# Four transformer layers in one kernel: weight splits, key rotation and expert selection moved or rewritten

## What was changed

Of the four pieces of the item `w_qkv2`, the split moves from the last two steps of the first wide stage into the first four tiles of the mix that follows it, on ACT and on DVE. In the routers the selection of the two experts, four operations over all tiles, becomes two fused operations for each tile, sixteen in all, with one link of the chain fewer (hence 19 for 21 and 21 for 23). In the narrow stages the query projection is cut two and two chunks instead of one and three, the pieces of several weight items are split at other steps, GpSimd adds the rotated keys at `g == 6` instead of `g == 5`, and ACT takes the high part of the output at `g == 3` instead of `g == 4`.

```diff
@@ -36,7 +36,7 @@
 UNITS = B * G
 FIRST = 6
 CHAINS = UNITS + 4
-ROUTED2 = 21
+ROUTED2 = 19
 WSCALE = 64.0
 UNSCALE = 1.0 / WSCALE
 QKV = DC * (HPG * P) + DC * 2 * P
@@ -113,7 +113,7 @@
 
 SCORES_AT = {2: (0, 1), 3: (2, 3), 4: (4, 5), 5: (6,), 6: (7,)}
 FIRST_SCORES_AT = {2: (0, 1), 3: (2, 3), 4: (4, 5), 5: (6, 7)}
-PROJ_Q_AT = {0: (0,), 1: (1, 2, 3)}
+PROJ_Q_AT = {0: (0, 1), 1: (2, 3)}
 PROJ_KV_AT = {5: (0,), 6: (1, 2, 3)}
 OUT_PROJ_AT = {6: (0,), 7: (1, 2, 3)}
 
@@ -134,7 +134,7 @@
 
     items = ((NUMBER["w_out0", 0], NUMBER["w_ffn0", 0]) if n == 0 else
              (NUMBER["w_out2", 0], NUMBER["w_ffn2", 0], NUMBER["w_ffn2", 1]))
-    for k, at in zip(items, ((-3, -2, -1, 0), (23, 24, 31, 32)) if n == 0 else ((-3, -2, 0, 1), (22, 25, 26, 29), (47, 49, 59, 61))):
+    for k, at in zip(items, ((-3, -2, 0, 1), (24, 25, 26, 27)) if n == 0 else ((-3, -2, 0, 1), (24, 25, 26, 27), (58, 59, 60, 61))):
         if j in at:
             return [(k, at.index(j))]
     return []
@@ -176,8 +176,6 @@
         return [(k, p), (k, p + 1)]
     if n == 1 and s == -1:
         return [(NUMBER[qkv, 1], 0), (NUMBER[qkv, 1], 1)]
-    if n == 0 and s >= UNITS - 2:
-        return [(NUMBER["w_qkv2", 0], 2 * (s - UNITS + 2)), (NUMBER["w_qkv2", 0], 2 * (s - UNITS + 2) + 1)] if s < UNITS else []
     g, p = divmod(s + 1 + n, B)
     if s >= -1 and p < PIECES and g <= 7:
         return [(NUMBER[qkv, g + 1] if g < 7 else NUMBER["w_ffn1", 0] if n == 0 else NUMBER["w_ffn3a", 0], p)]
@@ -691,7 +689,7 @@
                         q_lo(p)
                     if g == 5 and f < B:
                         max_lo(n, f)
-                    if rope and g == 5 and p < B:
+                    if rope and g == 6 and p < B:
                         roped_k(p)
                     if rope and g == 7 and p < B:
                         k_lo(p)
@@ -1495,7 +1493,7 @@
                         k_part(p)
                     if g == 6 and f < B:
                         max_hi(f)
-                    if g == (4 if b < B else 3) and b >= 1:
+                    if g == (3 if b < B else 3) and b >= 1:
                         out_hi(b - 1)
                     if rope and g == 4 and p < B:
                         q_part(p)
@@ -1729,6 +1727,8 @@
                         src = bank[b % 2 if n == 0 else k // 4]
                         op = act.activation(mixT(n, b)[0][:, k * P:k * P + w], src[:, 0:w], ACT.Copy)
                     op.then_inc(mx_hi, 1)
+                    if n == 0 and b < PIECES:
+                        high(NUMBER["w_qkv2", 0], b)
 
             def ffn2():
                 def relu(r):
@@ -1778,7 +1778,7 @@
             ffn2()
             wide(1, 1)
             norm_root(7)
-            router(2, 16, 64, 23)
+            router(2, 16, 64, 21)
             mix(1, 8)
 
 
@@ -2383,14 +2383,11 @@
                                                  ginv[:, :].unsqueeze(2).broadcast_to([P, B, 2]), ALU.mult))
                 else:
                     route_link(dve.memset(gates[:, :, :], 0.5))
-                places = c("iota")[:, 0:E].unsqueeze(1).broadcast_to([P, B, E])
-                for k, pick in enumerate((pick_a, pick_b)):
-                    op = dve.tensor_tensor(pick[:, :, 0:E], places, topf[:, :, k].unsqueeze(2).broadcast_to([P, B, E]),
-                                           ALU.is_equal)
-                route_link(op)
-                for k, pick in enumerate((pick_a, pick_b)):
-                    op = dve.tensor_tensor(pick[:, :, 0:E], pick[:, :, 0:E],
-                                           gates[:, :, k].unsqueeze(2).broadcast_to([P, B, E]), ALU.mult)
+                for b in range(B):
+                    dve.tensor_scalar(pick_a[:, b, 0:E], c("iota")[:, 0:E], topf[:, b, 0:1], gates[:, b, 0:1],
+                                      ALU.is_equal, ALU.mult)
+                    op = dve.tensor_scalar(pick_b[:, b, 0:E], c("iota")[:, 0:E], topf[:, b, 1:2], gates[:, b, 1:2],
+                                           ALU.is_equal, ALU.mult)
                 route_link(op)
                 route_link(dve.tensor_tensor(route[:, :, 0:E], pick_a[:, :, 0:E], pick_b[:, :, 0:E], ALU.add))
 
@@ -2431,6 +2428,8 @@
                 for b in range(B + 1):
                     if b < B:
                         mixed_low(b)
+                    if n == 0 and b < PIECES:
+                        low(NUMBER["w_qkv2", 0], b)
                     if b + 2 < B:
                         blend(b + 2)
                     if b >= 1:
```

## The computation

```python
x = x + L0_xattn(layernorm(x), ctx, itok, ...)   # 32 heads of 16, rotary positions, 8 key heads
x = x + L0_ffn(layernorm(x), ...)                # ternary weights, silu(gate) * up, 1792 wide
x = x + L1_xattn(layernorm(x), ctx, ...)         # 32 heads of 128, RMS norm of q and k, kv = [ctx, latents]
x = x + L1_ffn(layernorm(x), ...)                # 8 low-rank experts, the best 2 of each token
x = x + L2_xattn(layernorm(x), ctx, ...)         # 32 heads of 16
x = x + L2_ffn(layernorm(x), ...)                # 8 experts of 512x512, relu, mean of the best 2
x = x + L3_xattn(layernorm(x), ctx, mask, ...)   # 32 heads of 128, RMS norm of q and k
x = x + L3_ffn(layernorm(x), ...)                # dense base, and 16 low-rank experts, the best 2

def L1_ffn(x, router_w, router_b, A, Bm):        # the routing that the change touches
    probs = softmax(flat @ router_w.T + router_b)
    topv, topi = top_k(probs, 2)
    gates = topv / sum(topv)
    w = zeros((N, E)).at[arange(N)[:, None], topi].add(gates)
    h = einsum('nd,erd->ner', flat, A)
    return einsum('ner,eor->no', h * w[:, :, None], Bm) * SCALING
```

## Where the time went without the edit

| what | value |
|---|---|
| time, median of 3 | 2127.34 us (2126.31 to 2128.05) |
| profiled execution | 2127.34 us, span 2125.6 us |
| PE busy | 1965.8 us, 92% |
| DVE busy | 1581.5 us, 74% |
| ACT busy | 1357.1 us, 64% |
| GpSimd (POOL) busy | 204.7 us, 10% |
| chain that ended last | PE 57%, DVE 25%, ACT 9%, issue 5%, POOL 2%, DMA 1% |

### Its profile

One profiled execution on the slowest core, in us unless ns is written; L12 is line 12 of the kernel. 1 busy time (PEld: TensorE's weight loads), 2 busy tenths in 40 slices (PEclk: granted clock), 3 DMA queues, 4 the chain that ended last, 5 costly groups with the idle time before them and its releaser, 6 DMA issues.

```text
span 2125.6 us, 39912 instructions
## 1 busy us (share of the span) xinstructions
PE 1965.8 (92%) x13904; PEld 1135.0 (53%) x13904; DVE 1581.5 (74%) x4071; ACT 1357.1 (64%) x3945; POOL 204.7 (10%) x209
## 2 busy tenths in 40 slices
PE   4888999999999999999975888999899999999778
PEld 2554444466666666666633555444555555555444
DVE  6777555787777777777767767767898899898763
ACT  3875211387777777777753774434788888888621
POOL 3872000000000000000000553000000000000020
PEclk9999999999999999999998998999999999999999
DMA  6330112144445444543440330211133333333200
GB/s 226 71 56 31 52 38 70 50 87 98 92 83 110 95 83 93 102 93 73 93 99 16 75 66 26 80 50 50 48 69 93 89 74 91 73 83 84 60 6 40
DMA packets 318935, 157.65 MB, mean 74 GB/s; under 512 B 309648, under 2 KB 309648, under 8 KB 311312
## 3 DMA queue, kind: packets, MB, share of 16 engines
q1 hardware_dynamic: 318736, 155.09, 30.9%
HBM read 77.44 MB, written 2.10 MB: 37 GB/s over the span
## 4 chain that ended last, share of the span: by engine, by line
PE 57%; DVE 25%; ACT 9%; issue 5%; POOL 2%; DMA 1%; SPq 0%; ACTq 0%; DVEq 0%; POOLq 0%
PE bank L729 54%; ACT hid L1676 4%; DVE masked L2225 3%; DVE hid L2266 3%; DVE negmax L2229 2%; DVE wa_lo L1792 2%; DVE x L2238 2%; DVE oT_lo L2256 2%; DVE negmax_n L1966 1%; DVE wo_lo L1792 1%; ACT bd_hi L1553 1%; PE bank L824 1%; ACT k L1572 1%; DVE xnT_lo L1859 1%; DVE stats L1815 1%
## 5 line engine op out<-in xcount | busy, mean ns | idle before, releaser
L729 PE MATMUL bank<-xnT_hi,wa_hi 128*128 128x512 f16 x736 | 278.8, 379 | 4.6 <-PE bank L729 1.8
L729 PE MATMUL bank<-xnT_hi,wa_lo 128*128 128x512 f16 x736 | 278.8, 379 | 0.0
L729 PE MATMUL bank<-xnT_lo,wa_hi 128*128 128x512 f16 x736 | 278.8, 379 | 0.0
L729 PE MATMUL bank<-wo_hi,oT_hi 128*128 128x512 f16 x576 | 221.6, 385 | 29.4 <-DVE oT_lo L2256 28.1
L2266 DVE SCALAR_TENSOR_TENSOR hid<-probs,inv_total,hid 128x256 f16<-128x256 f32 (+1 forms) x512 | 179.9, 413 | 81.8 <-ACT hid L1676 81.8
L729 PE MATMUL bank<-wo_lo,oT_hi 128*128 128x512 f16 x576 | 221.8, 385 | 0.0
L729 PE MATMUL bank<-wo_hi,oT_lo 128*128 128x512 f16 x576 | 221.7, 385 | 0.0
L729 PE MATMUL bank<-wa_hi,xnT_hi 128*128 128x512 f16 (+3 forms) x640 | 202.1, 321 | 5.5 <-DVE hid L1928 2.6
L729 PE MATMUL bank<-wa_lo,xnT_hi 128*128 128x512 f16 (+3 forms) x640 | 202.1, 321 | 0.0
L729 PE MATMUL bank<-wa_hi,xnT_lo 128*128 128x512 f16 (+3 forms) x640 | 202.1, 321 | 0.0
L1635 ACT ACTIVATE probs<-bank,negmax,rms_r 128x256 f32<-128x256 f32 x256 | 141.0, 561 | 95.1 <-DVE negmax L2222 95.1
(11 more groups left out here) (259 smaller groups left out, 4793.6 us busy)
## 6 DMA issues: line engine op xcount, KB each, us to landing
raw<-in_w_qkv_dram SPq DMA_DIRECT2D x18, 1536.0 KB, 6.7
raw<-in_w_out_dram SPq DMA_DIRECT2D x18, 1024.0 KB, 5.3
raw<-in_w_ffn_dram SPq DMA_DIRECT2D x15, 1024.0 KB, 4.8
pT<-hid SPq DMA_TRANSPOSE x256, 3.1
raw<-in_w_ffn0d_dram SPq DMA_DIRECT2D x7, 512.0 KB, 3.5
x<-in_x_dram SPq DMA_DIRECT2D x4, 512.0 KB, 5.5
expert_b<-in_expert_b_dram SPq DMA_DIRECT2D x1, 2048.0 KB, 9.3
kT<-k SPq DMA_TRANSPOSE x128, 2.4
```

The costliest lines, as they stand in the source:

```text
L729: mm = pe.matmul(dst, l, r, start=start and k == 0, stop=stop and k == n - 1)
```

## Measured

Change in run time: +0.62%.

The kernel after took 2140.51 us (median of 4 runs, 2139.64 to 2141.53), the kernel before 2127.55 us beside it (2126.31 to 2128.05): ratio 1.0062, 95% interval 1.0051 to 1.0075. It is slower by 13 us.

A forecast was written before the change was run, and what follows sets the result against it. DVE was taken to set the pace in the mix, and a chain over PE, GpSimd and DVE in the narrow stages. Mix +2.7, routers +1.0, narrow stages +0.5 us gave +4.2 us: 2131.5 us, range 2124 to 2140 us.

The forecast's parts named there:

- the term for the routers: Routers' selection: sixteen small operations at 82 ns replace four; first and last router exposed, +0.5 us each, +1.0 us in all.
- The split moved into the mix: First mix, between the wide attention stages: four qkv split pieces add 3.6 us on DVE, part absorbed; +2.7 us.
- the removal from the end of the wide stage: End of the first wide stage: taking the qkv split pieces out there gives back nearly nothing.
- The crowding of the pieces in one tile: First narrow stage: all four weight split pieces fall within one tile, behind the query's rotation; +1 to +3 us.
- savings from the three moves of order: Narrow stages: later key rotation spares GpSimd some 2 us of waiting; earlier ACT output and even query projection save perhaps 1 us.
- This net term: Narrow stages: losses from the moved split pieces less savings from the reordering, +0.5 us net.
- The strongest counter-case: Narrow stages: moving key rotation and splits saves half a microsecond in each of fourteen passes; 7 us off, ending at 2124 us.

## Afterwards

### Why the prediction was wrong

It forecast 2131.5 us, 4 us above the kernel before, in a range up to 2140 us; it was 2140.51 us, 13 us above. The direction was right. Three parts make up the loss: with the old selection of the experts put back into the whole change 5.7 us came off, with the old split steps of the narrow stages 4.2 us, and the mix is 2.9 us longer in the trace. These add up to 12.8 us; the first two are differences of medians and good to some 4 us each. Step by step:

**The first cause is the term for the routers, and it was mis-sized: +1.0 us forecast, about 6 us measured.** The prediction took the price of one fused selection from the maxima, eight operations in 0.65 us, 82 ns each, and so 1.3 us for sixteen. The sixteen fused operations take 3.23 us in the kernel after, against 0.79 us for the four operations over all tiles that they replace, since one starts only some 0.20 us behind the other. A different kind of operation was taken as the yardstick. Better ones stood in the same trace: two of the old selection's own operations start 0.14 us apart, and sixteen at that distance would make 2.2 us; and a sum on a 128x8 tile in the chain of the router lasts 0.17 us and has no operand that is read for each partition. With two such operands one lasts 0.29 us. With this part of the change alone the kernel took 2133.47 us against 2127.06 us (ratio 1.0030, interval 1.0020 to 1.0040); with this part alone taken back from the whole change it took 2134.85 us instead of 2140.51 us. The Trainium skill says in "VectorE: DVE Perf Modes", section "The TRN2 errata — SBUF-src ops pay a fixed extra latency per instruction", that many small tiles pay a fixed cost each time where a single large one pays it once; the trace agrees, at 0.20 us between starts for 8 and for 16 elements.

**The prediction also had the wrong routers on the path.** It counted the first and the last as exposed and left out the second. The first passes on its 2.44 us. The second passes on 1.3 us: ACT's wait for its result rose from 6.3 to 8.7 us, and the matmuls behind it came 1.3 us later. The third passes on nothing, though its selection is 2.25 us longer: PE works 16.14 us without a break across it in both kernels, and what follows is 13.09 us later on both sides of it. So the traces show 3.8 us of the 6 us at the routers themselves, and where the other 2 us arise stays open.

**The split moved into the mix: right in place, cause and size.** It was forecast at +2.7 us, as DVE sets the pace there and the pieces can't be hidden. From the first blend to the last statistics the mix took 18.77 us instead of 15.90 us, 2.9 us more. Two terms inside this sum were off and nearly cancelled: up to 1.65 us of idle time was to absorb some of the pieces and a wait of 0.8 us for ACT was to be added, but DVE's idle time in the mix went from 1.96 to 1.34 us with that wait in it, so that only 0.6 us of the 3.5 us of pieces was absorbed. With only this moved it took 18.57 us there, and the kernel 2131.62 us against 2127.06 us (1.0014 to 1.0033). That the removal from the end of the wide stage gives nothing back was right as well: over that stage and the one ahead of it the distance between the two traces moved by less than 0.2 us.

**The narrow stages: one of the two places was seen, and what was set off against it did not come.** The crowding of the pieces in one tile was forecast at +1 to +3 us in the first narrow stage, and then reduced to a net +0.5 us by savings from the three moves of order. This net term is the second one that was mis-sized. The pieces alone made the kernel take 2134.80 us against 2127.06 us (1.0018 to 1.0043), and they were worth 4.2 us inside the whole change. The fourth tile grew from 17.34 to 20.73 us, as the pieces stand between the maxima of the scores, for which PE waits (3.5 us instead of 1.6 us); the fifth, which lost its pieces, gave 1.0 us back. These 2.4 us lie inside the +1 to +3 us. But the first tile grew from 14.04 to 16.55 us, as much again, which the prediction did not see at all: two pieces of the output weight are split one step later, and one of them now holds DVE for 1.55 us between that tile's maxima. The first and the fourth tile went back to 14.05 and 17.42 us when only the split steps were put back. The savings did not come: with the three moves alone the kernel took 2128.61 us against 2127.06 us (0.9996 to 1.0019), no gain that can be told from zero.

**The strongest counter-case fell with them.** It had small waits saved in fourteen passes add up to 7 us. The second tile of the first narrow stage has no pieces in either kernel; it was 14.70 us long and is 14.84 us, so nothing was saved in it. Nor are there fourteen passes with a key rotation: the second narrow stage has none, so moving it acts in the first alone.

**What stays open.** The parts measured alone add up to some 20 us, the whole change costs 13 us. The lower ends of their intervals add up to about 10 us, so this may be no more than the spread of the runs. The second narrow stage with the layer norm ahead of it is 4.2 us longer in the trace, which the prediction put at "a little". With only the split steps moved it was 2.3 us longer, and with everything but the split steps 1.0 us, so they have a part there too; but it was also 1.7 us longer with only the selection rewritten, which edits nothing there. PE's clock is a rival that no run separates. Of 160 us over the first narrow stage the granted clock was 0.95 before and 0.91 after, and each of the two tiles that grew holds a stretch at the lower level that it did not hold before, or a longer one. The clock alone does not make the stage longer, though: with the three moves of order alone it was 0.91 over the same 160 us, and the matmuls behind the stage came no later than in the kernel before. The Trainium skill describes in "TensorE: Matmul & The Clock Gate", section "HAM oscillation — how this bites in real kernels", that idle gaps of PE bring it to half rate so that the work behind them pays again; the trace agrees in so far as the longer tiles carry the lower clock. How much of the 4.2 us of the pieces is the clock and how much the wait itself, and why moving the qkv split alone cost nearer 5 us than 3 us, was not separated.

### What to carry to other kernels

Price a new small operation by a row of the same kind with the same kind of operands, and by the distance between the starts of neighbours; replacing four operations over eight tiles by two fused ones for each tile trades four starts for sixteen, and on a chain of small operations the number of starts is the cost. Then ask who waits for the chain: the same longer selection cost 2.4 us in the first router and nothing in the third, where PE had other work until after its end. Work that is off the critical engine still needs a place where no one waits for what comes behind it: four pieces spread over two tiles cost 2.4 us less than all four in one, most of them between the maxima that PE waits for. When a piece is shifted by a single step, look at what it then stands between: the first tile of the stage grew by 2.5 us that way. And when small savings are set against a loss, ask which row shows the wait that they are to remove.

### What the runs showed of the hardware

A TENSOR_SCALAR of DVE with two operands read for each partition lasts 0.28 to 0.30 us on 8 as on 16 elements and lets the next one start after 0.19 to 0.20 us, where one with constants lasts 0.17 us and eight MAX8 take 0.65 us together. The granted clock of PE differs between runs of one and the same kernel, and the longer runs are mostly those at the lower clock: with the split steps alone moved, six runs went from 2129.41 us at a mean clock of 0.981 to 2140.15 us at 0.973. Differences of some microseconds need several runs of both kernels.
